# Order of the five result stores at the end of an eight-core graph attention kernel

## What was changed

The loop that issues the stores takes the units in the order of a new constant instead of in rising order. Each store keeps its own wait, its size and its addresses, and the closing wait for all five is the same.

```diff
 ALONE = 2
+STORES = (0, 2, 1, 3, 4)
 SPLIT_UNITS = 2
...
-            for n, unit in enumerate(UNITS2):
+            for n in STORES:
                 if n < ALONE:
                     sp.wait_ge(y_done, n + 1)
                 else:
                     sp.wait_ge(y_last, n - ALONE + 1)
-                sp.dma_start(graphs(out_n, unit), y_of(unit)).then_inc(out_stored, 16)
+                sp.dma_start(graphs(out_n, UNITS2[n]), y_of(UNITS2[n])).then_inc(out_stored, 16)
             sp.wait_ge(out_stored, 16 * NU2)
```

## What the kernel has to compute

```python
h = relu(layernorm(x))                                # no scale, no shift
h = elu(gat_heads(h, adj, W_heads, a_heads))          # 4 heads, masked softmax over nodes
h = concatenate the 4 heads                           # [B, 128, 1024]
out = elu(gat_heads(h, adj, W_out[None], a_out[None])[:, 0])
ffn = maximum(out @ w1 + b1, 0) @ w2 + b2
y = ffn + out
mu, var = mean(y, -1), var(y, -1)
return x + (y - mu) / sqrt(var + 1e-5) * ln_gamma + ln_beta
```

## The kernel as it stood

| | us |
|---|---|
| time, median of 3 runs | 111.24 |
| time of the profiled execution | 111.25 |
| its span, slowest core (core 6) | 109.4 |
| spans of all eight cores | 108.9 to 109.4 |
| TensorE busy | 100.7 |
| VectorE busy | 93.5 |
| ScalarE busy | 73.9 |
| GpSimd busy | 52.3 |

### One profiled run, no edit

The page is one execution under the profiler, slowest core; times in us unless marked ns, Lnnn a source line. Parts: engine busy times, 40 slices in busy tenths (PEclk is TensorE's granted clock), DMA queues, the critical chain, the costliest instruction groups (busy, mean ns, idle before and its releaser), DMA issues.

```text
span 109.4 us, 2222 instructions; the slowest of 8 cores (108.9 to 109.4 us)
## 1 busy us (share of the span) xinstructions
PE 100.7 (92%) x718; PEld 91.0 (83%) x718; DVE 93.5 (85%) x269; ACT 73.9 (68%) x202; POOL 52.3 (48%) x56
## 2 busy tenths in 40 slices
PE   5989979999999999999999999999999999999600
PEld 2368858889997999999999999999999999999300
DVE  5769999979899999999897779999779779968940
ACT  2418478999899999895946974670745968775100
POOL 5226505198769700599974540012090440496920
PEclk9999999999999999999999999999999999999996
DMA  2899998200000000000000000000000000002065
GB/s 65 139 288 289 248 296 217 40 0 3 0 0 0 6 0 0 0 0 0 6 0 0 3 0 0 6 0 0 3 6 0 0 0 0 0 9 96 3 181 107
DMA packets 5536, 5.49 MB, mean 50 GB/s; under 512 B 900, under 2 KB 4868, under 8 KB 5524
## 3 DMA queue, kind: packets, MB, share of 16 engines
q1 hardware_dynamic: 5504, 5.31, 18.8%
q10 hardware_dynamic: 20, 0.03, 0.1%
HBM read 4.29 MB, written 1.05 MB: 49 GB/s over the span
## 4 chain that ended last, share of the span: by engine, by line
PE 85%; DMA 5%; DVE 3%; issue 1%; SPq 1%; DVEq 0%
PE bank L496 13%; PE bank L488 9%; PE bank L489 9%; PE bank L490 9%; PE bank L612 7%; PE bank L613 7%; PE bank L614 7%; DMA z<-in_L_gnn_W_heads_dram 5%; PE bank L644 3%; PE bank L582 3%; PE bank L563 3%; PE bank L683 3%; PE bank L691 2%; PE bank L523 2%; PE bank L538 2%; PE bank L545 1%
## 5 line engine op out<-in xcount | busy, mean ns | idle before, releaser
L1198 POOL TENSOR_TENSOR h_l<-elu_out,h_h 128x512 fp32r<-128x512 f32 x10 | 12.9, 1296 | 16.6 <-ACT h_h L826 13.9
L612 PE MATMUL bank<-wout_h,h_h 128*128 128x256 f32 x64 | 18.3, 286 | 0.0
L613 PE MATMUL bank<-wout_l,h_h 128*128 128x256 f32 x64 | 18.0, 281 | 0.0
L614 PE MATMUL bank<-wout_h,h_l 128*128 128x256 f32 x64 | 17.9, 280 | 0.0
L488 PE MATMUL bank<-g_h,wheads_h 128*128 128x256 f32 x48 | 13.9, 289 | 0.0
L490 PE MATMUL bank<-g_h,wheads_l 128*128 128x256 f32 x48 | 13.4, 280 | 0.0
L489 PE MATMUL bank<-g_l,wheads_h 128*128 128x256 f32 x48 | 13.4, 279 | 0.0
L1163 POOL TENSOR_TENSOR rstd<-ve,half_power 128x2 f32<-128x2 f32 (+1 forms) x10 | 6.9, 692 | 13.2 <-DVE ve L866 13.1
L738 ACT ACTIVATE z<-z,z_shift 128x128 f32<-128x128 f32 x32 | 12.5, 402 | 0.0
L998 DVE SCALAR_TENSOR_TENSOR elu_out<-elu_exp,bank 128x512 f32<-128x512 f32 x16 | 10.8, 681 | 1.6 <-ACT elu_exp L763 1.6
L612 PEld LDWEIGHTS bank<-wout_h,h_h 128*128 128x128 f32 x64 | 12.0, 188 | 0.2
(11 more groups left out here) (151 smaller groups left out, 303.6 us busy)
## 6 DMA issues: line engine op xcount, KB each, us to landing
z<-in_L_gnn_W_heads_dram SPq DMA_DIRECT2D x4, 256.0 KB, 5.6
elu_out<-in_L_gnn_W_out_dram SPq DMA_DIRECT2D x2, 512.0 KB, 9.1
x_in<-in_x_dram SPq DMA_DIRECT2D x3, 256.0 KB, 7.0
out_dram<-z SPq DMA_DIRECT2D x3, 256.0 KB, 3.4
w_f<-in_L_gnn_w_dram SPq DMA_DIRECT2D x2, 256.0 KB, 9.6
x_in<-in_x_dram SPq DMA_DIRECT2D x2, 128.0 KB, 2.4
ao_all<-in_L_gnn_a_out_dram SPq DMA_DIRECT2D x1, 256.0 KB, 11.0
out_dram<-z SPq DMA_DIRECT2D x2, 128.0 KB, 3.6
```

What stands on the lines that cost most here:

```text
L612: pe.matmul(psum, h1_h[:, p % 2, head, o, cols], wo_h[:, k, :], start=(k == 0), stop=False)
L613: pe.matmul(psum, h1_h[:, p % 2, head, o, cols], wo_l[:, k, :], start=False, stop=False)
L614: mm = pe.matmul(psum, h1_l[:, p % 2, head, o, cols], wo_h[:, k, :], start=False, stop=(k == KH - 1))
L1198: pool.tensor_tensor(place, value, high_part.bitcast(F32), ALU.subtract).then_inc(done["pool"], 1)
```

## Forecast, written ahead of the run

The output path, a final 768 KB burst of stores and its landing, was taken to bound the end. A gain of 1.0 us was taken, between drain prices of 0.77 and 1.25 us, giving 110.2 us, range 109.7 to 110.9 us.

## On the chip

The kernel now needs 1.0% less time.

The changed kernel takes 110.25 us (median of 7 runs, 109.79 to 110.47), against 111.33 us for the kernel before in the same comparison (110.88 to 111.83). The ratio is 0.990, with a 95% interval of 0.9884 to 0.9917, so 1.08 us are gone. The span of the slowest core goes from 109.4 to 108.3 us. In the comparisons further down, some runs of several kernels were disturbed and 2 to 13 us longer; all times and ratios given here leave those out.

The account below looks back on a forecast made before the run.

Parts of the forecast that it names:

- only the tail moves: Last seven microseconds, after the matmuls: the change acts only there, TensorE does not move, last results leave VectorE at 105.12 us.
- the store of unit 2 can start 1.25 us earlier without delaying unit 1: Output queue: unit 2's store starts near 102.8 us, is issued before 103.3 us; unit 1 still starts at 104.02 us.
- The size of the drain: Final store burst: 262 kB leave it, worth 0.77 us at 342 GB/s to 1.25 us at 209 GB/s.
- The earlier issue: SyncE, units 3 and 4: issued about 0.25 us earlier, counting only if the queue has drained by then.
- the bound from the landing time: Last store, unit 4: lands hardly faster than 2.3 us, against some 3.4 us; at most 1.1 us plus 0.25 us gained.
- The strongest rival: Closing wait: mostly fixed latency, so only unit 4's earlier issue counts, 0.2 us, time 111.0 us; no separate chance given.

## Looking back

### Why the prediction was right

**The main cause.** 256 KB of finished results, the store of unit 2, left the final burst of stores. Without changing the order or the number of issues, cutting the store of unit 2 from 256 KB to 32 KB gave 109.87 us, ratio 0.9882, which is all of the gain (the changed kernel: ratio 0.990). Keeping the new order but holding that store back until unit 1 was complete gave 111.03 us, ratio 0.9994, which is none of it. The kernel ends when the last store has landed, and that store has to wait for the bytes ahead of it.

**That only the tail moves.** The prediction said that TensorE and the other compute stay as they are, since the results of the last unit leave VectorE at 105.12 us either way. They left it at 105.07 us, and the difference lies in SyncE's last issues and in its closing wait.

**That the store of unit 2 can start 1.25 us earlier without delaying unit 1.** It was issued at 102.72 us (forecast: near 102.8 us), and the store of unit 1 started 1.28 us after the GpSimd step, against 1.29 us before. With the store of unit 2 left out altogether the tail was 5.25 us, just as with it moved forward, so where it stands now it is close to free.

**The size of the drain.** The prediction priced the 256 KB at 0.77 us (342 GB/s) to 1.25 us (209 GB/s) and took 1.0 us in all. The tail, from the start of GpSimd's last result step to the end of the closing wait, went from 6.22 to 5.25 us, and the medians from 111.33 to 110.25 us: 0.97 and 1.08 us, against a forecast time of 110.2 us. On the median of the eight cores the tail fell by 1.22 us, and the kernel with 32 KB in place of these 256 KB gained 1.28 us in its comparison, both near the upper price. The 1.0 us was picked between the two prices and not worked out, so it is in part luck that the time came within 0.05 us; that the gain lay between the prices is not.

**The earlier issue.** The prediction gave the last store an issue about 0.25 us earlier, worth something only if the queue has drained. It starts 0.36 us earlier (2.41 instead of 2.77 us after the start of GpSimd's last result step). The condition was the important part. Storing units 1 and 2 as one transfer moved the start of the last issue by the same 0.36 us with all bytes still in the burst, and the kernel took as long as before, ratio 1.0006; that issue lasted 0.81 us instead of 0.45 us and so ended no earlier. And with the issue late (2.69 us) but only 32 KB of unit 2 to store, nothing of the gain was missing. So the issue time is not a second term; what bounds the end on the slowest cores of both kernels is the drain.

**The step that failed: the bound from the landing time.** The prediction said that unit 4 can hardly land faster than 2.3 us, and that 1.1 us plus 0.25 us was therefore the most to be had. That 2.3 us was the quickest of five stores, and the quickest was the one of unit 0, of 256 KB. With the stores of units 1 and 3 left out, so that nothing was ahead of it, the last store, of 128 KB, took 0.34 us to issue and 1.4 us more to land, 1.74 us. The floor was 0.56 us too high, and the most that could be had was put too low by as much. The changed kernel itself falls below it: on cores 6 and 7 its last store took 0.44 us of issue and 1.5 and 1.4 us of wait. The mistake did no harm to the sum, because on the slowest core the drain of the stores of units 1 and 3 holds the landing above either figure (0.44 us of issue and 2.4 us of wait).

**The strongest rival.** It said that the wait after the last issue is mostly fixed latency, so that only an earlier issue counts and the time is 111.0 us. The fixed part is at most 1.74 us; of the old 3.45 us from the start of the last issue (0.45 us) to the end of the wait (3.0 us), 1.7 us were waiting behind other bytes. What refutes the rival is the kernel with the issue late and the bytes gone, which has the full gain. Starting the issue early with the bytes kept gave nothing, but is a weaker test, since that issue also ended no earlier.

### What to carry to other kernels

Where a kernel ends in a burst of stores, find the result that is complete while the transfers are idle, and see whether an in-order queue holds it behind a wait for something slower: here a store ready at 102.74 us stood behind one ready at 103.99 us. Price the move by its bytes over the rates of the burst, the early and the late one (here 0.77 and 1.25 us for a gain of 1.08 us), and do not add the saved issue time to it. Look also at what one store costs alone at the very end (1.74 us here), since moving more bytes out of the burst cannot bring it below that. On the slowest core of the changed kernel it still takes 2.84 us, so 1.1 us are left to be had there.

### What the runs showed of the hardware

**An issue can get longer behind a backlog.** SyncE's issue of the last store, of 128 KB, took 0.34 us with nothing ahead of it and 0.44 us in the changed kernel. It took 0.81 us when units 1 and 2 were stored as one transfer, so that it came 0.4 us behind its neighbour with 640 KB ahead of it. In that run, and in the one where ScalarE issued the store of unit 2, its end fell at 3.22 and 3.20 us after the start of GpSimd's last result step; in the kernel before it fell at 3.22 us. The bytes ahead are not all that counts: in both runs the store of unit 3, the one before the last, was issued in 0.34 us with 512 KB ahead of it. It looks as if SyncE were held until some of the bytes ahead had drained; no run separated what exactly it waits for.

**The rate of the burst is not the same on all cores.** In the kernel with units 1 and 2 merged, one execution shows core 2 at full rate to the end:

```profile
105.00:106.00 1.00, 0.00 (x0) 0.00 (x0) 0.11 (x1) 0.00 (x0) 0.00 (x0) 0.50 1.00 345
106.00:107.00 1.00, 0.00 (x0) 0.00 (x0) 0.00 (x0) 0.00 (x0) 0.00 (x0) 0.50 1.02 341
```

and core 5 at a falling one with the DMA engines no less busy:

```profile
105.00:106.00 1.00, 0.00 (x0) 0.00 (x0) 0.00 (x0) 0.00 (x0) 0.00 (x0) 0.79 1.07 279
106.00:107.00 1.00, 0.00 (x0) 0.00 (x0) 0.00 (x0) 0.00 (x0) 0.00 (x0) 0.50 1.10 205
```

Their closing waits were 2.0 and 3.4 us. The changed kernel shows the same on cores 6 and 7, with waits of 1.5 and 1.4 us against 2.2 to 2.4 us on the other six. Busy engines that move fewer bytes mean that the transfers themselves take longer. That eight cores store at about the same moment and share something on the way is a possible reason, but no run had fewer cores storing, so it was not tested. The traces do not settle it: with units 1 and 2 merged, the two cores that reached GpSimd's last result step latest by their own time (102.73 and 102.54 us, the others 102.00 to 102.32 us) had the shortest waits, 2.0 and 2.2 us against 3.0 to 3.4 us, but in the changed kernel the latest core (102.69 us) has one of the longest, 2.4 us. Since the time is that of the slowest core, the lower rate is the one to reckon with.

The Trainium skill, page "HBM Reference", section "Specifications (TRN2)", gives each core about 358 GB/s when both cores of a memory domain stream. The 342 to 345 GB/s of the fast stretches here are near that figure; the 191 to 209 GB/s in which the burst of the kernel before ended are well below it, and there the measurement decides.
